# Second half of x read in token layout and added on VectorE instead of transposed on TensorE, in a fused attention, routing and expert kernel

**Profile.** How to read it: one execution, slowest core, us unless ns; L and a number is a source line. 1 busy time by engine, 2 the same in 40 slices (tenths; PEclk the granted TensorE clock), 3 DMA queues, 4 the chain that set the end, 5 groups by cost and what they waited for, 6 DMA issues and landing times.

```text
span 1137.2 us, 13892 instructions; the slowest of 8 cores (1128.1 to 1137.2 us)
## 1 busy us (share of the span) xinstructions
PE 1016.2 (89%) x5049; PEld 478.5 (42%) x5140; DVE 236.4 (21%) x606; ACT 322.5 (28%) x531; POOL 260.6 (23%) x367
## 2 busy tenths in 40 slices
PE   3868816899999999999999999999999999999960
PEld 2424313344444444444444444444444444444420
DVE  2354363641200120012001200120012001100473
ACT  2333302330243024302430243024302430242272
POOL 2322211112142123212411231123112311211012
PEclk9878656999999999999999999999999999999985
DMA  9999873779999999999999999999999999999593
GB/s 268 195 207 223 216 142 74 133 132 160 169 163 187 174 169 161 184 172 173 164 183 173 172 163 180 174 173 163 179 177 174 158 180 178 167 164 184 186 363 144
DMA packets 55798, 201.84 MB, mean 177 GB/s; under 512 B 6564, under 2 KB 7076, under 8 KB 55220
## 3 DMA queue, kind: packets, MB, share of 16 engines
q0 software_dynamic: 47280, 170.55, 86.8%
q1 hardware_dynamic: 8452, 30.41, 7.7%
HBM read 298.05 MB, written 37.75 MB: 295 GB/s over the span
## 4 chain that ended last, share of the span: by engine, by line
PE 74%; DMA 9%; DVE 8%; issue 4%; ACT 1%; POOL 1%; DVEq 0%; SPq 0%; ACTq 0%; POOLq 0%
PE yA L633 32%; PE yB L672 17%; PE b L672 9%; PE yA L672 8%; DMA x1acc<-outsb,idx 4%; PE b L534 3%; DMA h<-x 2%; DVE cmp L1023 1%; DMA ring<-x1acc 1%; DMA outsb<-x1acc,idx 1%; PE b L569 1%; PE b L459 1%; PE b L468 1%; PE yA L519 0%; DVE outsb L1086 0%
## 5 line engine op out<-in xcount | busy, mean ns | idle before, releaser
L633 PE MATMUL yA<-exg,ring 128*128 128x512 bf16 x2001 | 447.5, 380 | 3.9 <-DVE exg L1005 1.4
L633 PEld LDWEIGHTS yA<-exg,ring 128*128 128x128 bf16 x2048 | 199.5, 98 | 241.1 <-issue 4.2
L1194 ACT ACTIVATE h<-yA,b1f 128x512 bf16<-128x512 f32 x256 | 175.9, 687 | 289.8 <-PE yA L633 281.5
L354 POOL DMA_DIRECT2D ring<-w x128 | 73.3, 572 | 624.9 <-PE yA L633 262.6
L672 PE MATMUL yB<-ring,h 128*128 128x512 bf16 x941 | 215.0, 379 | 1.0
L672 PEld LDWEIGHTS yB<-ring,h 128*128 128x128 bf16 x960 | 93.9, 98 | 113.0
L672 PE MATMUL b<-ring,h 128*128 128x512 bf16 x571 | 129.6, 379 | 0.3
L672 PE MATMUL yA<-ring,h 128*128 128x512 bf16 x495 | 113.7, 379 | 0.9
L1086 DVE SCALAR_TENSOR_TENSOR outsb<-yB,G,gb 128x512 f32<-128x512 f32 x28 | 21.0, 751 | 395.3 <-PE yB L672 381.3
L1214 ACT ACTIVATE gb<-b2bc,G 128x512 f32<-128x512 f32 x56 | 38.7, 716 | 171.0 <-DVE outsb L1086 171.0
L672 PEld LDWEIGHTS b<-ring,h 128*128 128x128 bf16 x576 | 56.4, 98 | 68.0
(11 more groups left out here) (207 smaller groups left out, 509.4 us busy)
## 6 DMA issues: line engine op xcount, KB each, us to landing
ring<-w POOLq DMA_DIRECT2D x256, 512.0 KB, 24.3
ring<-x1acc SPq DMA_DIRECT2D x14, 512.0 KB, 8.2
out<-ring POOLq DMA_DIRECT2D x14, 512.0 KB, 7.6
x1acc<-h SPq DMA_DIRECT2D x12, 512.0 KB, 5.7
h<-x SPq DMA_DIRECT2D x2, 2048.0 KB, 15.7
x1b<-ring SPq DMA_DIRECT2D x16, 256.0 KB, 12.9
outsb<-x SPq DMA_DIRECT2D x1, 2048.0 KB, 26.2
exg<-x SPq DMA_DIRECT2D x1, 2048.0 KB, 32.2
```

What stands on the lines that cost most here:

```text
L354: gpsimd.dma_start(out=dst[:, 0:2048], in_=src[0]).then_inc(s_w[gi % RING], 16)
L633: mm = tensor.matmul(o, wt[:, k, 128 * (kk % 4):128 * (kk % 4 + 1)], exT[:, k, :], start=(k == 0), stop=(k == 7))
L1194: scalar.activation(h1[:, 512 * kk:512 * (kk + 1)], yA[:, 512 * (kk % 2):512 * (kk % 2) + 512], AF.Gelu_apprx_tanh, bias=b1f[:, kk, e:e + ...
```

**Timings so far.**

| | before |
|---|---|
| median of 3 runs | 1139.51 us (1138.07 to 1146.65) |
| profiled execution, own time | 1140.23 us |
| its span, slowest core (cores 1128.1 to 1137.2) | 1137.2 us |
| PE busy | 1016.2 us (89%) |
| DVE busy | 236.4 us (21%) |
| ACT busy | 322.5 us (28%) |
| chain that ended last, PE / DMA / DVE | 74% / 9% / 8% |
| HBM read, written | 298.05 MB, 37.75 MB |

**Reference program.**

```python
# x: (8, 2048, 1024); per batch row
def attn(x):                                  # causal linear attention, K = 64
    Q = elu(x @ Wq.T) + 1; Kf = elu(x @ Wk.T) + 1; V = x @ Wv.T
    KV_sum = cumsum(Kf[..., :, None] * V[..., None, :], axis=1)
    K_sum = cumsum(Kf, axis=1)
    num = einsum('bsk,bskm->bsm', Q, KV_sum)
    den = einsum('bsk,bsk->bs', Q, K_sum)[..., None]
    return (num / (den + 1e-6)) @ Wo.T

def ffn(x):                                   # 8 experts, each picks 512 tokens
    Sm = swapaxes(softmax(einsum('bsh,eh->bse', x, Wg)), 1, 2)
    G, I = top_k(Sm, 512)
    ex = take_along_axis(x[:, None], I[..., None], axis=2)
    h1 = gelu(einsum('bekh,ehf->bekf', ex, W1) + b1)      # F = 4096
    out = G[..., None] * (einsum('bekf,efh->bekh', h1, W2) + b2)
    return zeros_like(x).at[b, I].add(out)

x = layernorm(x + attn(x))
x = layernorm(x + ffn(x))
```

**Change tried.** Besides the feature layout, the second half of x (groups 2 and 3) is read in token layout from a new input `xn`, 128 rows of 1024 per chunk, into the `xs` area of that chunk, which lies where groups 0 and 1 of x were; SyncE issues four such loads when group 0's PSUM tiles are complete and four when group 1's are. For these chunks `ymm` has no transposes, only the two projection matmuls. DVE adds the PSUM tile to the token rows in SBUF (`ya`), which frees the tile; square and normalisation then read and write SBUF. The normalised chunks 4 to 7 use the same areas as chunks 0 to 3, so that the loads of weights into ring slots 9 and 10 come six chunks later. In the last groups the order on PE, DVE and ACT is written out anew: two chunks' matmuls stand together, the router logits of group 3 are cut in two halves around the transposes of its attention output, `ndt(3)` comes before the last scale of group 2, and the last two normalisations stand in rounds 0 and 1 of the threshold search, where one stood in round 0.

```diff
--- before.py
+++ after.py
@@ -39,6 +39,7 @@
         return nc.dram_tensor(name, shape, dt, kind="ExternalInput").ap()
 
     x_d = din("x", [NG, 128, 8, 512])
+    xn_d = din("xn", [S // 2, D])
     wqk_d = din("wqk", [128, 8, 128])
     wkv_d = din("wkv", [128, 8, 128])
     wot_d = din("wot", [64, D])
@@ -170,7 +171,8 @@
         ndtb = ring[0:64, 7, 3584:4096]
         xb = [rsl(8, 1024 * i, 1024 * (i + 1)) for i in range(4)]
         xs = [rsf(9 + i // 2, 1024 * (i % 2), 1024 * (i % 2) + 1024) for i in range(4)]
-        xs += [h1f[:, 1024 * (i % 4):1024 * (i % 4) + 1024] for i in range(12)]
+        xs += xs
+        xs += [h1f[:, 1024 * i:1024 * (i + 1)] for i in range(8)]
         exT = exg[:, 0:4096].rearrange("p (k s) -> p k s", k=8)
         xg = exg[:, 4096:8192].rearrange("p (s d) -> p s d", s=4)
         b2f = b2bc[0:8, :]
@@ -250,6 +252,8 @@
         s_lc = sem("s_lc")
         s_lt = sem("s_lt")
         s_lg = sem("s_lg")
+        s_xl = [sem(f"s_xl{i}") for i in range(8)]
+        s_ys = sem("s_ys")
         s_sq = sem("s_sq")
         s_va = sem("s_va")
         s_rs = sem("s_rs")
@@ -313,6 +317,11 @@
             sync.dma_start(out=ci[:], in_=ci_d).then_inc(s_ci, 16)
             sync.dma_start(out=sel[:], in_=sel_d).then_inc(s_sel, 16)
             for cc in range(NCH):
+                if cc in (4, 8):
+                    sync.wait_ge(s_y, cc)
+                    for i in range(cc - 4, cc):
+                        sync.dma_start(out=xs[8 + i], in_=xn_d[128 * i:128 * (i + 1), :]
+                                       ).then_inc(s_xl[i], 16)
                 sync.wait_ge(s_x1, cc + 1)
                 sync.dma_start(out=x1acc[128 * cc:128 * (cc + 1), :],
                                in_=xs[cc]).then_inc(s_xs[cc], 16)
@@ -402,14 +411,14 @@
                 for c in range(4):
                     cc = 4 * g + c
                     xconv(cc)
-                    if cc in (4, 5):
-                        gpsimd.wait_ge(s_cv, 4)
-                        gpsimd.wait_ge(s_xs[2 * (cc - 4)], 16)
-                        gpsimd.wait_ge(s_xs[2 * (cc - 4) + 1], 16)
-                        wload(cc + 5)
                     if cc in (8, 9):
                         gpsimd.wait_ge(s_pk, NG)
                         wload(cc + 3)
+                    if cc in (10, 11):
+                        gpsimd.wait_ge(s_cv, 8)
+                        gpsimd.wait_ge(s_xs[4 + 2 * (cc - 10)], 16)
+                        gpsimd.wait_ge(s_xs[5 + 2 * (cc - 10)], 16)
+                        wload(cc - 1)
             gpsimd.wait_ge(s_nt, 2 * NG)
             gpsimd.wait_ge(s_y, NCH)
             wload(6)
@@ -513,24 +522,28 @@
                         tensor.wait_ge(s_cf, 16)
                         tensor.wait_ge(s_ge, 1)
                         tensor.wait_ge(s_wot, 16)
-                if cc >= 2:
+                if 2 <= cc < 10:
                     tensor.wait_ge(s_x1, cc - 1)
-                for j in range(8):
-                    tensor.matmul(yt[:, 128 * j:128 * (j + 1)], xf[g][:, j, cs], IDF,
-                                  is_transpose=True, start=(j % 4 == 0), stop=False)
+                elif cc >= 10:
+                    tensor.wait_ge(s_ys, cc - 9)
+                if g < 2:
+                    for j in range(8):
+                        tensor.matmul(yt[:, 128 * j:128 * (j + 1)], xf[g][:, j, cs], IDF,
+                                      is_transpose=True, start=(j % 4 == 0), stop=False)
                 if c == 0:
                     tensor.wait_ge(s_nt, 2 * g + 2)
                     tensor.matmul(b7[0:9, :], gws[:], ndtf, start=False, stop=True
                                   ).then_inc(s_lx, 1)
-                tensor.matmul(yt[:, 0:512], ndtb[:, cs], wot[:, 0:512], start=False, stop=True)
+                tensor.matmul(yt[:, 0:512], ndtb[:, cs], wot[:, 0:512], start=(g >= 2),
+                              stop=True)
                 tensor.matmul(yt[:, 512:1024], ndtb[:, cs], wot[:, 512:1024],
-                              start=False, stop=True).then_inc(s_y, 1)
-
-            def lgx(g):
+                              start=(g >= 2), stop=True).then_inc(s_y, 1)
+
+            def lgx(g, j0=0, j1=8):
                 tensor.wait_ge(s_x[g], 16)
                 if g > 0:
                     tensor.wait_ge(s_lg, g)
-                for j in range(8):
+                for j in range(j0, j1):
                     tensor.matmul(b7[0:9, :], wgc[:, j, :], xf[g][:, j, :],
                                   start=(j == 0), stop=False)
 
@@ -587,22 +600,32 @@
             num(0)
             lgx(0)
             trn(0)
-            for g in range(1, NG):
+            for g in range(1, 3):
                 ymm(g - 1, 0)
                 attn(g)
                 lgtr(g - 1)
                 ymm(g - 1, 1)
-                if g + 1 < NG:
-                    proj(g + 1)
+                proj(g + 1)
                 ymm(g - 1, 2)
                 num(g)
                 lgx(g)
                 ymm(g - 1, 3)
                 trn(g)
+            ymm(2, 0)
+            ymm(2, 1)
+            attn(3)
+            lgtr(2)
+            ymm(2, 2)
+            num(3)
+            lgx(3, 0, 4)
+            ymm(2, 3)
+            trn(3)
+            lgx(3, 4, 8)
             ymm(3, 0)
+            ymm(3, 1)
             lgtr(3)
-            for c in range(1, 4):
-                ymm(3, c)
+            ymm(3, 2)
+            ymm(3, 3)
 
             for r in range(6):
                 for c in range(16):
@@ -797,27 +820,43 @@
                                      rd4[:].unsqueeze(2).broadcast_to((128, 4, 64)),
                                      ALU.mult).then_inc(s_nd, 1)
 
-            def nrm_a(cc):
-                if cc % 4 == 0:
-                    g = cc // 4
-                    vector.wait_ge(s_lt, g + 1)
-                    vector.tensor_copy(lgs[:, cc:cc + 4, :].rearrange("p c e -> p (c e)"),
-                                       b7[:, 0:36]).then_inc(s_lg, 1)
-                    vector.wait_ge(s_lg, g + 1)
-                    dv(vector.tensor_tensor(m2[:, cc:cc + 4].unsqueeze(2),
-                                            lgs[:, cc:cc + 4, 8:9], lgs[:, cc:cc + 4, 8:9],
-                                            ALU.mult))
+            def lgc(g):
+                vector.wait_ge(s_lt, g + 1)
+                vector.tensor_copy(lgs[:, 4 * g:4 * g + 4, :].rearrange("p c e -> p (c e)"),
+                                   b7[:, 0:36]).then_inc(s_lg, 1)
+                vector.wait_ge(s_lg, g + 1)
+                dv(vector.tensor_tensor(m2[:, 4 * g:4 * g + 4].unsqueeze(2),
+                                        lgs[:, 4 * g:4 * g + 4, 8:9],
+                                        lgs[:, 4 * g:4 * g + 4, 8:9], ALU.mult))
+
+            def ya(cc):
+                vector.wait_ge(s_y, cc + 1)
+                vector.wait_ge(s_xl[cc - 8], 16)
+                vector.tensor_tensor(xs[cc], yy[cc % 2][:], xs[cc], ALU.add
+                                     ).then_inc(s_ys, 1)
+
+            def yv(cc):
                 vector.wait_ge(s_sq, cc + 1)
                 vector.scalar_tensor_tensor(var[:, cc:cc + 1], ssq[:, cc:cc + 1], 1.0 / D,
                                             m2[:, cc:cc + 1], ALU.mult,
                                             ALU.subtract).then_inc(s_va, 1)
 
+            def nrm_a(cc):
+                if cc % 4 == 0:
+                    lgc(cc // 4)
+                yv(cc)
+
             def nrm_b(cc):
                 vector.wait_ge(s_rs, cc + 1)
                 if cc >= 8:
+                    vector.wait_ge(s_ys, cc - 7)
+                    src = xs[cc]
+                else:
+                    src = yy[cc % 2][:]
+                if 4 <= cc < 8:
                     vector.wait_ge(s_xs[cc - 4], 16)
                     vector.wait_ge(s_cv, cc - 3)
-                vector.tensor_scalar(xs[cc], yy[cc % 2][:], lgs[:, cc, 8:9],
+                vector.tensor_scalar(xs[cc], src, lgs[:, cc, 8:9],
                                      rstd[:, cc:cc + 1], ALU.subtract,
                                      ALU.mult).then_inc(s_x1, 1)
 
@@ -908,13 +947,39 @@
                 smax_b(g - 1)
                 for i in range(4):
                     gsplit(g - 1, i)
-            for c in range(4):
-                nrm_a(12 + c)
-                if c == 3:
-                    smax_a(3)
-                    smax_b(3)
-                else:
-                    nrm_b(12 + c)
+            ya(8)
+            mask(3)
+            lgc(2)
+            ya(9)
+            yv(8)
+            nrm_b(8)
+            stev(3)
+            yv(9)
+            nrm_b(9)
+            ya(10)
+            ndiv(3)
+            yv(10)
+            ya(11)
+            nrm_b(10)
+            yv(11)
+            nrm_b(11)
+            smax_a(2)
+            smax_b(2)
+            for i in range(4):
+                gsplit(2, i)
+            ya(12)
+            ya(13)
+            lgc(3)
```

(27 more changed lines are left out.)

**Outcome.** Change in run time: +0.52%.

The kernel got slower: 1145.49 us median against 1139.45 us for the kernel before in the same comparison, 23 runs each; ratio 1.0052, 95% interval 1.004 to 1.0065.

A forecast was written before the change was run, and what follows sets the result against it. It took routing at 80 to 150 us, which must end before the first expert starts, as the bound, PE being almost always busy afterwards. A 2 to 5 us gain, less up to 1.3, gave 1139.5 - 3.5 = 1136 us, range 1130 to 1142.

The forecast's parts named there:

- The work on the engines: Last group before the experts: DVE starts at 130.5 to 133.5 us, takes about 10.7, ends 141.2 to 144.2; gain 2 to 5.
- PE's waiting for ACT's copies: Routing, 80 to 150 us: PE's 1.95 us wait after the first chunk's transposes (101.10 us) was said to stay.
- the removed transposes: Routing on PE: eight chunks of f32 transposes, 1.09 us each at full clock, 1.97 at half, about 13 us in all.
- predicted net gain of 3.5 us: Whole kernel: experts start earlier once routing ends sooner, 1139.5 - 3.5 = 1136 us.
- The additions: Routing on DVE: eight additions over 128x1024 f32 out of PSUM, estimated at 1.34 us each, 10.7 us in all.
- A second normalisation in the threshold rounds: Threshold rounds: two normalisations stand where one stood, returning up to 1.3 us of the gain.
- A lower clock: Routing on PE, granted clock 0.66 to 0.75: less work may hold it lower, so the last group's router matmuls give some back.
- DMA room: 100 to 140 us: DMA shares of 0.82 and 0.87 were said to leave room for 4.2 MB more reads.
- relief at 80 to 100 us: Weight loads on DMA: the first two loads moved from the x areas to later were said to relieve this stretch.
- a way to a slower kernel: Token rows compete with weights and stall the additions, late weights hold up the first gather; 5 us lost gives 1144.5.

**Why the prediction was wrong.**

**The main cause.** The change postponed the weights of ring slots 9 and 10 from 84 and 93 us to 126 and 129 us, because the x areas in those slots are now used twice. That put 4 slots of weights (9 to 12) on the DMA engines between 115 and 130 us, before the last stores, and 3 more (6 to 8) beside and behind those stores, all ahead of expert 0's gather. The DMA share at 140 to 160 us went from 0.56 to 1.04, POOL waited 21.9 us for the last store of bf16 rows instead of 1.4, and PE got its first gathered rows at 185.1 us instead of 177.2 (slowest cores). With those two slots loaded behind the gather, and nothing else altered, the kernel took 1135.51 us, ratio 0.9966 [0.9946, 0.9985] to the kernel before instead of 1.0052. The kernel before, with these two slots postponed to the same chunks and nothing else, took 0.38% more (1.0038 [1.0021, 1.0054]). With 3.9 of the 4.2 MB of token rows not read, the changed kernel stayed at 1.0062 [1.0038, 1.0085].

**The work on the engines: right.** The prediction expected DVE to begin the last group at 130.5 to 133.5 us and the last softmax at 141.2 to 144.2. It was 131.48 and 142.12, against 134.26 and 146.15 before. It also said that PE's waiting for ACT's copies stays, so that the removed transposes count only in part. For group 2 it did (1.95 us before, 2.97 after); the like wait for group 3, 1.95 us before, was gone. The pick of expert 0's tokens started 4.0 us earlier in the mean over the cores (166.0 against 170.1 us). The predicted net gain of 3.5 us is also about what the kernel gained with slots 9 and 10 behind the gather: 0.34%, or 3.9 us of 1139. But that isn't a clean measure of the engines' gain: those two slots were then loaded later than in either kernel, and the kernel before wasn't run with them behind its gather.

**Sizes on the engines.** The additions were put at 1.34 us each and took 1.23. The normalisation took 0.81 us out of SBUF against 1.34 us out of PSUM. A second normalisation in the threshold rounds was put at up to 1.3 us: from the last softmax to the pick it took 25.32 us, against 24.57 before. A lower clock was feared to make the last group's router matmuls slower: the sixteen took 5.54 + 3.60 = 9.14 us against 9.05, though the granted clock fell from 0.66 to 0.58 at 100 to 120 us.

**DMA room: the step that failed.** The prediction read the shares of 0.82 and 0.87 at 100 to 140 us as room for 4.2 MB of token rows, and booked the moved weights only as relief at 80 to 100 us, with no cost where they land. They are as much work for the queues as before, at a time that has a deadline behind it: the DMA share went to 1.04 at 120 to 160 us and the gathered rows came 7.9 us later on the slowest core, so that a forecast gain of 3.5 us became a loss of 6. The room that mattered was at 140 to 160 us before (0.56), where the last store landed with a wait of 1.4 us. The prediction did name a way to a slower kernel: the token rows arrive late and stall the additions, and late weights hold up the first gather, 1144.5 us. The measured 1145.49 us is near that price by luck: nothing waited for the token rows, and leaving out most of them changed neither POOL's wait (21.9 us) nor, within the intervals, the ratio. Its last link, a late first gather, did occur, through the postponed slots; its price lay outside the stated range of 1130 to 1142 us.

**How the delay acts.** POOL waits for the stores to land, then issues slot 8, then the gather. With the queues full, the last store, 256 KB, took about 24 us (issued at 151.30, POOL went on at 175.23), against 3.4 us before (152.45 to 155.84). When the weights of slots 6 and 7 were issued only after the stores had landed, the gather was issued 7.7 us sooner in the mean (168.2 against 175.9), but the experts started at the same time (188.2 against 188.3), because its rows came in only after the weights ahead of them. The Trainium skill, in "DMA: Bandwidth & Descriptors", section "Queues, rings and completion order", says that each DMA engine takes turns between the queues it has work for, a packet at a time. That agrees with a small store on SyncE's queue being slowed by weights on POOL's queue; the turns themselves aren't seen in these traces.

**From 5.6 us later to 6 us slower.** The experts' first matmul came 5.6 us later in the mean over the cores, and their last ended 5.5 us later (1097.7 to 1103.2 us), so the late start reaches the end of the experts whole. In the profiled executions themselves the mean span rose by only 0.5 us, from 1133.0 to 1133.6, because the tail behind the experts was shorter (30.5 against 35.3 us); but that is one execution of each kernel. Over the executions behind the ratios, 27 of the kernel before (taken beside the runs of the experiments) and 18 of the changed one, the mean over the cores rose from 1130.6 to 1135.6 us, 5.0 us, and the slowest core from 1137.0 to 1143.1 us, 6.2 us. So the late start accounts for about 5 of the 6 us. The rest is that the cores lie a little further apart: neighbouring cores (0 and 1, 2 and 3, ...) differed by 8.6 us in the mean against 7.6, with 0.7 to 16 us and 0.8 to 20 us in single executions. In the kernel before, the spans of two neighbours move against each other from execution to execution (correlation -0.63 to -0.72 in the four pairs). The Trainium skill ("HBM Reference", "Specifications (TRN2)") says that the two cores of a pair share the bandwidth of their HBM domain. That one core gets ahead while its neighbour falls behind agrees with it, but no run here separated it.

**Open.** Postponed to the later chunks, the two slots cost 0.38% in the kernel before; in the changed kernel, having them ahead of the gather instead of behind it cost 0.86% (0.9966 / 1.0052 = 0.9914). These aren't the same comparison, and the kernel before with the slots behind its gather wasn't run, so it stays open how much of the 0.34% gained comes from that place rather than from the engines. Of the 0.38% (4.3 us), the first expert matmul shows 1.9 us in one execution, and the mean over the cores of eight executions 3.2 us. Part of the difference between 0.38% and 0.86% may be that an earlier pick has more to lose. Another part may be a gap: on core 0 of the changed kernel the DMA share fell to 0.63 at 170 to 175 us, just as POOL came out of its wait for the store and issued slot 8, and in the kernel before with the same delay it stayed at 1.03. This was read from traces and not tested.

**What to carry to other kernels.**

When a change lets two buffers share a place, look for the loads that had to wait for that place, and follow them to where they land: a transfer moved out of a busy stretch is moved into another, and it can hurt where something with a deadline, here a store and a gather behind it, goes through the same DMA engines. Read the DMA share in the stretch just ahead of the next dependent transfer, and where it would be full, try the bulk loads that have time behind that transfer instead of ahead of it. With the two slots behind the gather the changed kernel was 0.34% faster than the kernel before, about 4 us; with them in front it was 6 us slower. And read the effect of a change on the spans of the cores from many executions: one pair of profiles gave a mean span that rose by 0.5 us where many gave 5.0.

**What the runs showed that had not been expected.**

- A normalisation over 128x1024 f32 took 0.81 us from SBUF to SBUF and 1.34 us from PSUM to SBUF on DVE; an addition of a PSUM tile and an SBUF tile took 1.23 us. The Trainium skill ("VectorE: DVE Perf Modes", "Why PSUM operands drop a tier") says that a faster mode needs both SBUF read ports, while PSUM has one for DVE, and that an f32 operation with a PSUM operand runs at the single rate; the three durations agree with it.
- The last store of 256 KB landed within 3.4 us where the DMA share was 0.56 around it, and after about 24 us where it was 1.04.
- Issue order within the backlog hardly mattered for the start of the experts: a gather issued 7.7 us earlier, behind the same weights, let them start at the same time (188.2 against 188.3 us).
- One of two neighbouring cores ended well ahead of the other in nearly every execution, by 7.6 us in the mean for the kernel before and 8.6 us for the changed one, and which of them led changed from execution to execution.
